# Attention scores from 32-row products without placing transfers, attended values over 64 rows, and shared PSUM banks

**Profile.** How to read it: one execution, slowest core, us unless ns; L and a number is a source line. 1 busy time by engine, 2 the same in 40 slices (tenths; PEclk the granted TensorE clock), 3 DMA queues, 4 the chain that set the end, 5 groups by cost and what they waited for, 6 DMA issues and landing times.

```text
span 2174.6 us, 59059 instructions
## 1 busy us (share of the span) xinstructions
PE 1912.4 (88%) x23984; PEld 1231.2 (57%) x24176; DVE 1636.6 (75%) x2426; ACT 1318.4 (61%) x2295; POOL 1180.0 (54%) x1044
## 2 busy tenths in 40 slices
PE   5327799999999999999998999999999999878997
PEld 2103566666666666666665666656666666525775
DVE  4686777778778777878777877777777877547997
ACT  3133666776676666666676666766667666545443
POOL 3001666576555765557755677555675655302764
PEclk8658999999999999999999999999999999989999
DMA  3000454334544444434444443444434443210000
GB/s 119 0 0 10 106 140 100 96 94 106 132 99 98 99 114 133 99 92 103 104 118 106 104 103 97 107 129 99 99 91 108 104 100 94 65 50 1 1 1 20
DMA packets 110937, 187.11 MB, mean 86 GB/s; under 512 B 25679, under 2 KB 43725, under 8 KB 109773
## 3 DMA queue, kind: packets, MB, share of 16 engines
q1 hardware_dynamic: 110668, 183.32, 33.6%
HBM read 21.76 MB, written 1.05 MB: 10 GB/s over the span
## 4 chain that ended last, share of the span: by engine, by line
PE 56%; ACT 18%; DVE 13%; issue 6%; DMA 4%; SPq 2%; POOL 1%; another core or an unknown queue 0%; DVEq 0%; ACTq 0%; POOLq 0%
PE bank L523 9%; PE bank L534 8%; PE bank L467 6%; PE bank L494 6%; PE bank L442 4%; ACT arena L851 4%; DMA arena<-xres 3%; DVE arena L1219 3%; PE bank L444 3%; PE bank L443 3%; ACT arena L845 2%; PE bank L702 2%; PE bank L692 2%; ACT arena L826 2%; ACT arena L827 2%
## 5 line engine op out<-in xcount | busy, mean ns | idle before, releaser
L1219 DVE SCALAR_TENSOR_TENSOR arena<-bank,arena 128x512 f32<-128x512 f32 x768 | 516.0, 735 | 1.4 <-ACT arena L827 1.0
L1436 POOL TENSOR_TENSOR arena<-arena 128x512 f32<-128x512 f32 x192 | 244.0, 1271 | 454.1 <-ACT arena L827 454.1
L1446 POOL TENSOR_TENSOR arena<-arena 128x512 f32<-128x512 f32 x192 | 246.8, 1286 | 284.9 <-DVE arena L1219 284.9
L857 ACT ACTIVATE arena<-bank 128x512 f32<-128x512 f32 x192 | 114.7, 597 | 352.1 <-PE bank L523 352.1
L1233 DVE TENSOR_REDUCE arena<-bank 128x8 f32<-128x512 f32 x192 | 132.3, 689 | 244.2 <-remote 244.2
L523 PEld LDWEIGHTS bank<-arena 128*64 128x64 f32 x6144 | 198.3, 140 | 200.9 <-ACT arena L851 121.1
L523 PE MATMUL bank<-arena 128*64 128x64 f32 x6144 | 225.0, 227 | 52.5 <-ACT arena L851 52.5
L494 PEld LDWEIGHTS bank<-arena 128*32 128x32 f32 x12288 | 180.3, 110 | 147.4 <-issue 146.5
L1447 POOL TENSOR_TENSOR arena<-arena 128x512 f32<-128x512 f32 x192 | 257.4, 1340 | 0.0
L1227 DVE SCALAR_TENSOR_TENSOR arena<-bank,arena 128x1024 f32<-128x1024 f32 x192 | 233.8, 1218 | 16.8 <-POOL arena L1447 12.5
L1451 POOL TENSOR_TENSOR arena<-arena 128x512 f32<-128x512 f32 x192 | 200.5, 1044 | 63.8 <-DVE arena L1243 63.8
(11 more groups left out here) (242 smaller groups left out, 3674.0 us busy)
## 6 DMA issues: line engine op xcount, KB each, us to landing
arena<-arena SPq DMA_DIRECT2D x384, 128.0 KB, 2.3
arena<-arena SPq DMA_DIRECT2D x768, 64.0 KB, 2.0
arena<-arena SPq DMA_DIRECT2D x96, 384.0 KB, 3.4
arena<-in_wqkv SPq DMA_DIRECT2D x6, 1536.0 KB, 8.4
arena<-arena SPq DMA_DIRECT2D x96, 96.0 KB, 3.6
arena<-in_wo SPq DMA_DIRECT2D x6, 512.0 KB, 5.4
xraw<-xres SPq DMA_DIRECT2D x24, 128.0 KB, 3.2
arena<-xres SPq DMA_DIRECT2D x24, 128.0 KB, 3.2
```

Of the source, the lines that this page charges most:

```text
L1219: ins = dve.scalar_tensor_tensor(t4[:, o, :], bank[a][:, :], lp[:, pi // GROUPS // B, gain:gain + 1], rot_s[:, at_ + t, :], ALU.mult, ALU. ...
L1436: pool.tensor_tensor(sqs[:, i % 2, :], sqb[:, i % 2, 0, :], sqb[:, i % 2, 1, :], ALU.add).then_inc(p["sqadd"], 1)
L1446: pool.tensor_tensor(dst[:, 0, :], t4[:, 0, :], t4[:, 1, :], ALU.subtract)
```

**Old kernel.**

| what | value |
|---|---|
| time, median of 3 (lowest to highest) | 2168.96 us (2164.8 to 2170.26) |
| the profiled execution: its own time, its span | 2176.45 us, 2174.6 us |
| TensorE matmuls, busy | 1912.4 us (88%), 23984 records |
| TensorE weight loads, busy | 1231.2 us (57%), 24176 records |
| VectorE, ScalarE, GpSimd busy | 1636.6 us (75%), 1318.4 us (61%), 1180.0 us (54%) |
| DMA | 187.11 MB in 110937 packets |
| chain that ended last | PE 56%, ACT 18%, DVE 13%, issue 6%, DMA 4% |

**Task.**

```python
q, k, v = split(x @ Wqkv)                       # 16 heads of 64
q = l2norm(q) * qs; k = l2norm(k) * ksc
q = q * cos * scale + rotate_half(q) * sin * scale
k = k * cos * inv + rotate_half(k) * sin * inv
sim = einsum('bhwie,bhwje->bhwij', bq, bk2) * QK_SCALE      # 32 queries x 64 keys
attn = softmax(where(mask, -max, sim), -1)
out = einsum('bhwij,bhwje->bhwie', attn, bv2) @ Wo
# then layer norm, x @ W1, a * gelu(gate), @ W2
```

**Modification.** Each score becomes the sum of two products over 32 rows (first halves, second halves), which read q and k where rotation leaves them. The twelve DMAs per group, the tiles they filled and q's zeros are gone. The two units of a group are scored together into banks 5 and 6, in the second with heads exchanged pairwise among the quarters of the output. The turned probabilities lose their zeros, and attended values are products over 64 rows, one half of the rows into bank 4, the other into bank 2. Bank 2 holds norms, turned probabilities and attended values in turn, bank 4 values and attended values. The reciprocal norm goes to SBUF. The feed-forward part uses bank 7 alone, one step per unit, with two of its gate results copied out by ScalarE first. The engines' orders within a unit change with that.

```diff
-        qbd = take(2 * 2 * 2 * T).rearrange("p (s p2 h t) -> p s p2 h t", s=2, p2=2, h=2)
-        kb = take(2 * 2 * (WIN + T)).rearrange("p (s p2 t) -> p s p2 t", s=2, p2=2)
+        qb = take(2 * 2 * T).rearrange("p (s a t) -> p s a t", s=2, a=2)
+        kb = take(2 * 2 * (WIN + T)).rearrange("p (s a t) -> p s a t", s=2, a=2)
         vflat = take(2 * 2 * 4 * GD)
         vb = vflat.rearrange("p (s o m d) -> p s o m d", s=2, o=2, m=4)
-        qst = take(2 * T).rearrange("p (a t) -> p a t", a=2)
-        kst = take(2 * T).rearrange("p (a t) -> p a t", a=2)
+        rn = take(2 * T).rearrange("p (s t) -> p s t", s=2)
         sqb = take(4 * T).rearrange("p (x a t) -> p x a t", x=2, a=2)
-        pts = take(4 * 2 * 128).rearrange("p (j k c) -> p j k c", j=4, k=2)
+        pts = take(4 * 128).rearrange("p (j c) -> p j c", j=4)
         hflat = take(1024)
         probs = hflat.rearrange("p (s w k) -> p s w k", s=2, w=UW)
         oflat = take(8 * T)
...
-            def place(i):
-                pi = i // 2
-                need(sp, p["scale_dve"], i + 1)
-                for pair in range(2):
-                    for a in range(2):
-                        if i % 2 == K:
-                            sp.dma_start(kb[64 * a:64 * a + 64, pi % 2, pair, WIN:], kst[64 * pair:64 * pair + 64, a, :]) \
-                                .then_inc(k_in, 16)
-                            continue
-                        for h in range(2):
-                            to, of = 64 * a + HALF * h, 64 * pair + HALF * h
-                            sp.dma_start(qbd[to:to + HALF, pi % 2, pair, h, :], qst[of:of + HALF, a, :]).then_inc(q_in, 16)
...
@@ -325,7 +309,7 @@
                 if b == 0 and u == 2 and 0 < layer < DEPTH:
                     need(sp, p["y_mm"], n)
                     load_out(layer)
-                if b == 1 and u == 0 and 0 < layer < DEPTH:
+                if b == 1 and u == 2 and 0 < layer < DEPTH:
                     need(sp, p["fa_mm"], 3 * (n - 1))
                     load_w1(layer)
                 if b == 1 and u == 5 and 0 < layer < DEPTH:
@@ -341,15 +325,13 @@
             sp.wait_ge(s["ln_out"], after(1))
             shift_tokens(0)
             for un in range(FIRST, LAST):
-                n, u, i, pi = un // UNITS, un % UNITS, un + 4, un // 2
+                n, u = un // UNITS, un % UNITS
                 if u == 0 and 0 <= n + 1 < ROWS and n + 1:
                     shift_tokens(n + 1)
-                if 0 <= i - 1 < 2 * NG:
-                    place(i - 1)
-                if un % 2 and 0 <= pi + 1 < NG:
-                    shift_values(pi + 1)
-                if u == 1 and 0 <= n - 1 < ROWS:
+                if u == 2 and 0 <= n - 1 < ROWS:
                     shift_row(n - 1)
+                if un % 2 == 0 and 0 <= un // 2 < NG:
+                    shift_values(un // 2)
                 load_weights(n, u)
...
             def norms(i):
                 need(pe, p["sqadd"], i + 1)
-                need(pe, p["scale_dve"], i)
+                need(pe, p["o_out"], min(i - 4, NU))
+                need(pe, p["log_act"], i)
                 pe.matmul(bank[2][:, :], blocks_s[:, :], sqs[:, i % 2, :], start=True, stop=True).then_inc(p["n2_mm"], 1)
...
+            def values(v):
+                pi, c = v // 2, v % 2
                 n, g = pi // GROUPS, pi % GROUPS
                 if c == 0:
                     need(pe, p["split"], piece(n // B, g, V))
-                need(pe, p["v_out"], 2 * pi + c)
-                need(pe, p["gelu_act"], 3 * gates)
+                need(pe, p["v_out"], v)
+                need(pe, p["o_out"], v - 2)
                 for j in range(2):
...
+            def head(x, quarter):
+                return quarter ^ x
+            def scores(pi):
+                need(pe, p["sub_dve"], 2 * pi)
+                need(pe, p["scale_dve"], 2 * pi + 2)
                 for wl in range(UW):
-                    t0 = (hf * UW + wl) * WIN
                     at_ = 64 * slot(wl)
-                    for hd in range(GH):
-                        pe.matmul(bank[5][WIN * hd:WIN * hd + WIN, at_:at_ + 64],
-                                  qbd[:, pi % 2, hd // 2, hd % 2, t0:t0 + WIN],
-                                  kb[:, pi % 2, hd // 2, t0:t0 + 2 * WIN],
-                                  start=(wl == 0), stop=False)
-                pe.matmul(bank[5][:, :], identb[:, :], maskb[:, 0:512] if first else maskb[:, 512:1024],
-                          start=False, stop=True).then_inc(p["s_mm"], 1)
+                    for a in range(2):
+                        for x in range(2):
+                            t0 = (x * UW + wl) * WIN
+                            for quarter in range(GH):
+                                hd = head(x, quarter)
+                                rows = slice(HALF * hd, HALF * hd + HALF)
+                                pe.matmul(bank[5 + x][WIN * quarter:WIN * quarter + WIN, at_:at_ + 64],
+                                          qb[rows, pi % 2, a, t0:t0 + WIN], kb[rows, pi % 2, a, t0:t0 + 2 * WIN],
+                                          start=(wl == 0 and a == 0), stop=False)
+                for x in range(2):
+                    pe.matmul(bank[5 + x][:, :], identb[:, :], maskb[:, 512 * x:512 * x + 512], start=False, stop=True) \
+                        .then_inc(p["s_mm"], 1)
             def turn(un):
                 need(pe, p["norm_pool"], un + 1)
+                need(pe, p["log_act"], min(un + 5, 2 * NG))
                 need(pe, p["o_out"], un)
                 for j in range(4):
-                    mm = pe.transpose(bank[6][:, 128 * j:128 * j + 128],
+                    mm = pe.transpose(bank[2][:, 128 * j:128 * j + 128],
                                       probs[:, un % 2, 2 * j:2 * j + 2, :].rearrange("p w k -> p (w k)"), ident_s[:, :])
                 mm.then_inc(p["t_mm"], 1)
             def attend(un):
-                pi, hf = un // 2, un % 2
+                pi, x = un // 2, un % 2
                 need(pe, p["pt_out"], un + 1)
-                need(pe, p["v_out"], 2 * pi + 2)
+                need(pe, p["v_out"], min(un + 3, 2 * NG))
+                need(pe, p["o_out"], un)
                 need(pe, v_shifted[pi % 2], 32 * (pi // 2 + 1))
-                for pair in range(2):
-                    for j in range(4):
-                        for h in range(2):
-                            o = bank[6][64 * h:64 * h + 64, 256 * pair:256 * pair + 256] \
-                                .rearrange("p (m k o q) -> p m k o q", m=2, k=2, o=2)
-                            hd = 2 * pair + h
-                            mm = pe.matmul(o[:, j // 2, :, j % 2, :],
-                                           vb[:, pi % 2, 1 - j % 2, 2 * hf + j // 2, DH * hd:DH * hd + DH],
-                                           pts[:, j, :, WIN * hd:WIN * hd + WIN], start=True, stop=True)
+                for j in range(4):
+                    for pair in range(2):
+                        at_ = 128 * pair + 64 * (j // 2) + WIN * (j % 2)
+                        for k in range(2):
+                            rows = slice(64 * k, 64 * k + 64)
+                            for h in range(2):
+                                hd = 2 * pair + h
+                                to = WIN * head(x, hd)
+                                mm = pe.matmul(bank[(4, 2)[k]][64 * h:64 * h + 64, at_:at_ + WIN],
+                                               vb[rows, pi % 2, 1 - j % 2, 2 * x + j // 2, DH * hd:DH * hd + DH],
+                                               pts[rows, j, to:to + WIN], start=True, stop=True)
                 mm.then_inc(p["pv_mm"], 1)
...
+            def between_values_and_turn(n, u):
+                if u == 1 and 0 <= n - 2 < ROWS:
+                    up(n - 2, 2)
+                if u == 3 and 0 <= n - 1 < ROWS:
+                    mean(n - 1)
+                if u == 5 and 0 <= n - 1 < ROWS:
+                    gate(n - 1, 0)
+                if u == 7 and 0 <= n - 1 < ROWS:
+                    up(n - 1, 0)
+            def between_turn_and_attend(n, u):
+                if u == 0 and 0 <= n - 2 < ROWS:
+                    up(n - 2, 1)
+                if u == 2 and 0 <= n - 2 < ROWS:
+                    down(n - 2)
+                if u == 4 and 0 <= n - 1 < ROWS:
+                    spread(n - 1)
+                if u == 6 and 0 <= n - 1 < ROWS:
+                    gate(n - 1, 2)
+                if u == 1 and 0 <= n - 1 < ROWS:
+                    project_out(n - 1, (6, 7))
+                if 0 <= n < ROWS and u in (4, 5, 6, 7):
+                    project_out(n, {4: (0,), 5: (1, 2), 6: (3,), 7: (4, 5)}[u])
+            def behind_attend(n, u):
+                if u == 5 and 0 <= n - 1 < ROWS:
+                    gate(n - 1, 1)
             need(pe, z["cm_done"], B)
             for un in range(FIRST, LAST):
-                n, u, i, pi = un // UNITS, un % UNITS, un + 4, un // 2
-                if 0 <= un < NU:
```

(204 more changed lines are left out.)

33 lines of the change are left out of this document (10 added, 23 removed).

**After the run.** The edit cost 22.7% of the run time.

| | before | after |
|---|---|---|
| time, median | 2169.61 us | 2660.69 us (2657.0 to 2663.74) |
| ratio | | 1.2268, interval 1.2244 to 1.2292 |
| TensorE matmul busy, records | 1912.4 us, 23984 | 2114.1 us, 42608 |
| DMA moved | 187.11 MB | 88.69 MB |

The median before, 2169.61 us, has one run more than the one above. The change costs 491 us: between the two profiled executions TensorE is busy 202 us longer and idle 282 us longer (544.4 against 262.2 us of the span). One stretch of the attention stage after, which answers to the earlier trace rows: TensorE's busy share falls and the granted clock with it, and the other engines fall too, so none of them took over.

The account below looks back on a forecast made before the run. The prediction took TensorE to bound the attention stage and summed scores -14, attended values -96, waits -40, fourth unit +18, issue and shared bank +28 to -104 us: 2065 us, range 1960 to 2255.

Parts of the forecast that it names:

- Eight tiles side by side, 7.3 ns a score record, 14 us saved.: Scores: 256 records for two units over eight tiles take 1.9 us plus 0.16 tail instead of 2.20; 96 pairs save 14 us.
- The prediction's rival: Scores: a record stays at 14.7 ns whatever the tile, +163 us, about 2250 us in all; chance of slower 0.34.
- Attended values fall from 1.15 to 0.65 us, 96 us saved.: Attended values: half the columns over four tiles, 8 ns a record, 0.65 us with the tail; 192 units save about 96 us.
- 40 us of waits come back: Attended values' wait for copies of turned probabilities (36.0 us) and the mean's for its DMA (34.4) give back 40 us.
- 18 us for the unit with nothing between turn and attention: Fourth unit of a row: nothing between turn and attention, about 0.75 us each, adds 18 us in 24 rows.
- 28 us for issue and the shared bank: Allowance of 28 us added for issue cost and the feed-forward part that now shares one bank.
- The removed DMAs give nothing by themselves.: Removed DMAs ran beside TensorE, the bound of the attention stage, so dropping them saves nothing by itself.

**Why the prediction was wrong.**

The forecast was 2065 us, 104 us less than before; the kernel took 2660.7 us, 491 more, far outside its range of 1960 to 2255.

**The main cause.** TensorE ran out of instructions. Two score products over 32 rows in place of one over 128 doubled the score records to 24576, and all 256 of a group of four heads stand in one run behind 64 of attended values. (A record is a matmul with its weight load, so it is two instructions.) TensorE's instructions come in packets of 256, the next at the soonest some 3.3 us after the last, while 128 records are worked off in 1.3 to 1.9 us. So the engine stops in the middle of the run, mostly for 0.6 to 2.3 us at a time. The trace of the changed kernel shows the tie: 125 stops, each a whole number of times 256 instructions after the last and each ended 2.1 to 2.9 us after a packet had started. Of the 484 us between the profiled executions, 245 are these gaps and 101 the added busy time of the score records (312.0 against 211.3 us). The rest is the lower clock on the other matmuls, some 64 us by estimate, and the waits of the new order.

With the second product left out the kernel took 2250.6 us, so the second 12288 records cost 410 us, 33 ns each, where the trace shows 10.2 to 13 ns of loads for one. With the same records, but with projection, norms and values inside the score run and with ScalarE's and VectorE's work reordered so that the turning of the probabilities does not wait for the scores just made, it took 2389.2 us: 271 us came back, and the gaps of the score run fell from 245.0 to 14.1 us. Two runs show that the gaps come from the number of instructions in a run, and not from the 32 rows, the shared banks or the new order. Products over 128 rows of the same count took 2613.7 us and kept 190 us of gaps, and the kernel before with every score product issued four times took 3046.6 us with stops of the same kind, 316.4 us in all, where the records alone would have given about 2710 us (an estimate: 192 units times 2.8 us).

The Trainium skill, "Advanced Engine Details and Errata", section "ISA Cache", states lines of 16 KB or 256 instructions and "Only 2 cache lines!". The packet size of this trace, 16.4 KB for 256 instructions, agrees. Its order of events fits two lines as well: in the score run the next packet started 1.15 us (median) after TensorE had resumed with a new block, and no run here counts the lines directly.

**"Eight tiles side by side, 7.3 ns a score record, 14 us saved."** The step that failed. The price was halved from 14.7 ns because the array's work was to spread over eight tiles instead of four, and bringing and issuing the instructions was put at nothing here (28 us elsewhere in the sum stood for issue cost and a shared bank together). In place of 1.9 us and a tail the run of a pair of units took 6.15 us in the mean, against 2.16 before: 383 us lost over 96 pairs instead of 14 saved. Even between stops, at a clock of 1.00, 128 loads took 1.31 us, 10.2 ns each; at that price alone the pair would have cost 0.57 us more than before, some 55 us in all (an estimate). More tile positions did help: 32-row products on four positions cost 14.3 ns, on eight 10.2. They brought less than the half that was forecast. The prediction's rival, 14.7 ns a record whatever the tile, came nearer with 2250 us, but it too lacked the supply. With the gaps nearly gone the second product's records still cost 139 us (2389.2 less 2250.6), or 11 ns each; these two kernels differ in order as well, so this is a consistency and not a separate proof. The Trainium skill, "TensorE: Matmul & The Clock Gate", section "Measured speedup vs the span model", gives about 4 ns of issue overhead for a tile; this trace has 10.2 ns for a load and matmul of a 32 by 32 tile, and the measurement decides.

**"Attended values fall from 1.15 to 0.65 us, 96 us saved."** Wrong in size: the stage takes 1.06 us from its start to the next work where it took 1.08. The forecast halved the record's 31.6 ns twice, once for half the columns and once for four tiles instead of two, to 8 ns. The trace has 15.9 ns, one halving, for twice as many records. Which of the two halvings stayed out, and whether issue or the 64-column load sets the 15.9 ns, was not tried.

**"40 us of waits come back, 18 us for the unit with nothing between turn and attention, 28 us for issue and the shared bank."** The gain was there: over the whole spans the mean's wait for its DMA fell by 40.4 us and the idle ahead of attended values by 18.8. The 18 us were about right: that unit waits 0.5 us a row, some 12 us in 24 rows. The shared bank 2 costs more than was set aside. Idle ahead of the turning rose from 1.1 to 66.4 us; in one unit the norm's logarithm, which reads the same bank, ends at 1103.30 and turning starts at 1103.39. Idle ahead of the norms rose from 9.9 to 42.7 us, once a row, for the copy of attended values, which ScalarE does behind the gelu and a table load (in one row the load runs from 1108.26, the copy ends at 1110.22, and the norms start at 1110.31 after 1.92 us idle). With the second product left out these waits and 62.6 us of score gaps leave the kernel 81 us slower than before. That is what the change would be without its added score records: not faster.

**"The removed DMAs give nothing by themselves."** Not contradicted: 187.11 MB became 88.69 MB, and the time rose. No run took the transfers alone away.

**The clock.** Not forecast. In the stretch shown it went from 1.00 to 0.62 and 0.50 after the first stop, it was 0.92 over the stage instead of 0.99, and the projection's matmuls there started 0.42 instead of 0.23 us apart. With the score products over 128 rows the clock was 0.99, and TensorE's busy time outside the scores and the mask was 64 us less, which is the estimate used above. Why the clock fell in one kernel and not in the other, with stops in both, stays open.

**What to carry to other kernels.**

Before a product is split into smaller tiles, count the instructions of the longest unbroken run of short ones, the neighbours' included, and compare its time per 256 with the closest spacing of the instruction packets in a trace. Here a run that used up 256 instructions in under 3.3 us went idle as soon as those in hand were gone. Splitting the score run in two gave only 39 us, since its neighbour was short as well and each half used only four tile positions, which made the records dearer. Long matmuls inside the run took its gaps away, and the time followed once the turning of the probabilities no longer waited for the scores just made. An "issue" idle can be this supply or a semaphore wait. It is supply where it falls in the middle of a run, the stops are whole multiples of 256 instructions apart, and a packet of the instruction queue started 2 to 3 us before each ends. It is a wait where it falls at a stage's first instruction and another engine ends just before.

**What the runs showed of the hardware.**

- TensorE's instructions come in 16.4 KB packets of 256, at the closest 3.22 to 3.36 us apart in each of the changed kernels and in the kernel before with fourfold scores (13 ns an instruction). In the score runs of the change the engine resumed 2.1 to 2.9 us after a packet's start, and the next packet started 1.15 us (median) after that.
- A load and matmul pair of 32 by 32 tiles with 64 moving columns cost 10.2 ns on eight tile positions and two banks, and 14.3 ns on four positions and one bank, both at a clock of 1.00. Products over 128 rows on four column positions cost about the same as the latter, 14.7 ns, so the positions in use counted and not the rows.
- A pair in 64 by 64 tiles with 32 moving columns cost 15.9 ns, against 31.6 ns for 128 by 64 tiles with 64.
- In the run of 32-row products shown above the granted clock fell to its lower level (0.50, 1.2 GHz) after 1.5 us of idle. It did not after each stop: in another run it stayed at 1.00 through stops of 0.68 and 2.01 us, and over the stage it was 0.92 in the change, 0.96 to 0.98 with two runs of 128, and 0.98 to 0.99 with 128-row products.
